# Single-head attention: a product of the Q and K weights in place of the key projection, and four PSUM banks for the items

**Profiler page.** The page is one execution under the profiler, slowest core; times in us unless marked ns, Lnnn a source line. Parts: engine busy times, 40 slices in busy tenths (PEclk is TensorE's granted clock), DMA queues, the critical chain, the costliest instruction groups (busy, mean ns, idle before and its releaser), DMA issues. The chain is left out here.

```text
span 2890.1 us, 69049 instructions
## 1 busy us (share of the span) xinstructions
PE 2571.9 (89%) x25218; PEld 1347.3 (47%) x25218; DVE 1989.6 (69%) x2310; ACT 1630.0 (56%) x2890; POOL 1726.3 (60%) x1148
## 2 busy tenths in 40 slices
PE   3699999999999999999999899999889988996989
PEld 1244444444444444444444444444334444442986
DVE  5787877878787787877878778787155555553344
ACT  1366666666666666666666666666535555544202
POOL 3377777777777777777777677777733233322230
PEclk8799999999999999999999999999999999998999
DMA  4011111010111101111011111101013333334432
GB/s 167 23 24 24 32 28 34 24 24 23 24 42 28 24 23 24 28 27 39 23 24 24 24 38 26 30 24 38 1 30 70 62 65 65 63 62 86 110 89 116
DMA packets 211832, 125.31 MB, mean 43 GB/s; under 512 B 149696, under 2 KB 182464, under 8 KB 211136
## 3 DMA queue, kind: packets, MB, share of 16 engines
q1 hardware_dynamic: 211520, 120.94, 17.7%
HBM read 28.33 MB, written 8.39 MB: 13 GB/s over the span
## 5 line engine op out<-in xcount | busy, mean ns | idle before, releaser
L437 POOL TENSOR_TENSOR pair_sum<-probs 128x1024 f32<-128x1024 f32 x512 | 1212.4, 2368 | 556.3 <-ACT probs L511 556.3
L511 ACT ACTIVATE probs<-ring_ps 128x512 f32<-128x512 f32 x2048 | 1112.1, 600 | 604.1 <-PE ring_ps L704 599.7
L849 DVE TENSOR_REDUCE part_max<-quad_ps 128x4 f32<-128x2048 f32 x512 | 1169.6, 2284 | 229.3 <-PE quad_ps L694 224.5
L704 PE MATMUL ring_ps<-q_stack,k_stack 97*128 97x256 f16 x4096 | 643.7, 278 | 7.7 <-ACT probs L511 5.9
L716 PE MATMUL avs_ps<-probs,v_keys 128*32 128x256 f32 x8224 | 561.5, 391 | 2.2 <-POOL pair_sum L437 2.2
L704 PEld LDWEIGHTS ring_ps<-q_stack,k_stack 97*128 97x128 f16 x4096 | 306.6, 98 | 390.8 <-issue 222.3
L1191 POOL TENSOR_TENSOR prob_part<-prob,prob_part 128x1024 f16<-128x1024 f32 x64 | 136.2, 2127 | 361.9 <-ACT prob_part L1245 361.9
L694 PE MATMUL quad_ps<-k_high,q_high 32*128 32x512 f16 x2048 | 209.3, 399 | 132.9 <-DVE part_max L849 91.9
L721 PE MATMUL avs_ps<-pair_sum,ones 128*32 128x256 f32 x4112 | 320.5, 384 | 0.0
L716 PEld LDWEIGHTS avs_ps<-probs,v_keys 128*32 128x32 f32 x8224 | 216.8, 110 | 205.6 <-issue 103.8
L1329 PE MATMUL s_ps<-ks,qs 128*128 128x512 f16 x768 | 184.5, 392 | 22.3 <-DVE qs L1384 22.2
(11 more groups left out here) (244 smaller groups left out, 3457.2 us busy)
## 6 DMA issues: line engine op xcount, KB each, us to landing
q_stack<-q_high SPq DMA_DIRECT2D x256, 64.0 KB, 2.0
k_stack<-k_high SPq DMA_DIRECT2D x256, 64.0 KB, 2.0
style<-style_in SPq DMA_DIRECT2D x16, 1024.0 KB, 10.0
X<-x_in SPq DMA_DIRECT2D x8, 1024.0 KB, 15.5
q_stack<-q_low SPq DMA_DIRECT2D x128, 64.0 KB, 2.0
k_stack<-k_low SPq DMA_DIRECT2D x128, 64.0 KB, 2.0
out<-X SPq DMA_DIRECT2D x8, 1024.0 KB, 4.0
probs<-w_in SPq DMA_DIRECT2D x2, 1024.0 KB, 8.6
```

The costliest lines, as they stand in the source:

```text
L437: nc.gpsimd.tensor_tensor(pair_sum[step % 2][:], probs_of[:, :, 0:QUARTER], probs_of[:, :, QUARTER:2 * QUARTER], ALU.add).then_inc(add_don ...
L511: nc.scalar.activation(probs[step % 4][:, g, :], bank_of(s, step, g, is_last(u)), ACT.Exp, scale=HEAD_SCALE).then_inc(act_free, 1)
L704: last = nc.tensor.matmul(out[:, kb * QUARTER:(kb + 1) * QUARTER], k_stack[s][0:MAX_ROW + 1, g, j * P:(j + 1) * P], q_stack[s][0:MAX_ROW + ...
L849: nc.vector.reduce_max(part_max[:, :, i, half], quad_ps[:], AX.X).then_inc(quad_free, 1)
```

**Old kernel.**

| what | value |
|---|---|
| median of 3 runs | 2887.4 us |
| the profiled execution, and its span | 2891.79 us, 2890.1 us |
| PE busy, DVE, ACT, POOL, share of the span | 89%, 69%, 56%, 60% |
| mean granted TensorE clock | 0.964 |
| first and last start of a scores matmul (L1329) | 2118.3 us, 2638.2 us |
| PE busy from 2250 to 2316 us, granted clock | 58.43 of 66.00 us, 0.99 |
| maximum of a block (L1457, DVE) | 1224 ns |
| exponential, scaling, cast of a block (L1233, L1238, L1245, ACT) | 1114, 1149, 1045 ns |
| high part of a q or k item (L1213, ACT), low part (L1384, DVE) | 683 ns, 747 ns |
| transposing DMA, issue to landing (median) | 3.1 us |

**Reference program.**

```python
h = _group_norm(x, gn_w, gn_b)
hf = h.reshape(B, C, H * W)
q = jnp.einsum('oc,bcn->bno', qw, hf) + qb
k = jnp.einsum('oc,bcn->bno', kw, hf) + kb
v = jnp.einsum('oc,bcn->bno', vw, hf) + vb
scale = C ** (-0.5)
w_ = jax.nn.softmax(jnp.einsum('bnc,bmc->bnm', q, k) * scale, axis=-1)
o = jnp.einsum('bnm,bmc->bnc', w_, v)
o = jnp.einsum('oc,bnc->bon', ow, o) + ob[None, :, None]
return x + o.reshape(B, C, H, W)
```

**Patch.** The scores are (Wq h + bq) . (Wk h + bk). The kernel now forms Wk'Wq once, on TensorE in f32, and splits the product as it did the weights; the projected queries are (Wk'Wq) h + Wk'bq, and the normalized input h is used as the keys. The k items are gone. What depends on the query alone (a term for each row) drops out of the softmax, yet is still computed ("row terms") and used in the two small operations that follow each maximum. The parts of h now have two buffers by batch, the items four PSUM banks, and the q items are spread over steps 3, 4 and 7. The host transposes two of the weights.

```diff
-    ((("k", 0), ("k", 1)), (("k", 2), ("k", 3))),
-    ((("q", 0), ("q", 1)), ()),
+    ((("q", 0),), (("q", 1),)),
+    ((("q", 2),), ()),
     ((("out", 0),), (("gn", 0), ("gn", 1))),
     ((("out", 1),), ()),
-    ((("q", 2), ("q", 3)), ()),
+    ((("q", 3),), ()),
 )
-FIRST_ITEMS = CB + 4 * CB
+FIRST_ITEMS = CB + 2 * CB
+ITEM_BANKS = 4
...
-        item_ps = ctx.enter_context(nc.psum_tensor("item_ps", [P, 2, HALF], F32))
+        item_ps = ctx.enter_context(nc.psum_tensor("item_ps", [P, ITEM_BANKS, HALF], F32))
...
+            def row_terms(e, out):
+                for i in range(BLOCKS):
+                    for k in range(CB):
+                        last = nc.tensor.matmul(out[:, i:i + 1], h_parts[e][0][:, k, i * P:(i + 1) * P],
+                                                row_weight[:, k:k + 1], start=(k == 0), stop=(k == CB - 1),
+                                                skip_group_check=True)
+                return last
...
+                    if e is not None and j == CB - 1:
+                        last = row_terms(e, out[:, 12:12 + BLOCKS])
...
                             last = nc.tensor.matmul(s_ps[i % 2][:, half, :], q_part[e][qx][:, k, at],
-                                                    k_part[e][kx][:, k, half * HALF:(half + 1) * HALF],
+                                                    h_parts[e][kx][:, k, half * HALF:(half + 1) * HALF],
...
+            for m in range(CB):
+                for k in range(CB):
+                    last = nc.tensor.matmul(s_ps[1][:, 0, m * C:(m + 1) * C], w_full[:, k, WQ + m * P:WQ + (m + 1) * P],
+                                            w_full[:, k, WK:WK + C], start=(k == 0), stop=(k == CB - 1))
+            last.then_inc(wqk_made, 1)
...
-            for x, item in enumerate([("k", j) for j in range(4)] + [("q", j) for j in range(4)]):
-                emit_item(0, 0, item, x % 2, CB + x + 1)
+            row_terms(0, s_ps[1][:, 1, 32:32 + BLOCKS]).then_inc(row_made, 1)
+            for x, item in enumerate([("q", j) for j in range(4)]):
+                emit_item(0, 0, item, (CB + x) % ITEM_BANKS, CB + x + 1)
...
-                    dve.wait_ge(max_link, done)
-                    nc.vector.tensor_scalar(neg_max[:, at], row_max[:, at], -ATT_SCALE, None,
-                                            ALU.mult).then_inc(max_made, 1)
+                    dve.wait_ge(max_link, 2 * done - 1)
+                    if i == 0:
+                        dve.wait_ge(term_made, n + 1)
+                    term = row_term[e][:, i:i + 1]
+                    nc.vector.tensor_scalar(true_max[:, at], row_max[:, at], term, ATT_SCALE, ALU.add,
+                                            ALU.mult).then_inc(max_link, 1)
+                    dve.wait_ge(max_link, 2 * done)
+                    nc.vector.scalar_tensor_tensor(out=neg_max[:, at], in0=term, scalar=ATT_SCALE, in1=true_max[:, at],
+                                                   op0=ALU.mult, op1=ALU.subtract).then_inc(max_made, 1)
```

More of the change, by code:

```diff
@@ L1038 @@
 LAST_ITEMS = len(LAST_ORDER)
-SPLIT_ITEMS = [item for item in ITEM_ORDER if item[0] in "vkq"]
-FIRST_ITEMS = CB + 4 * CB
-assert ITEMS % 2 == 0 and LAST_ITEMS % 2 == 0 and FIRST_ITEMS % 2 == 0
+SPLIT_ITEMS = [item for item in ITEM_ORDER if item[0] in "vq"]
+FIRST_ITEMS = CB + 2 * CB
+ITEM_BANKS = 4
+assert 2 * ITEMS % ITEM_BANKS == 0
 def is_last_batch(n):
@@ L1072, in single_head_layer @@
         w_full = t["shared"]
-        wqk_part = [sb(f"wqk_part{i}", [P, CB, 2 * C], F16) for i in range(2)]
+        wqk_part = [sb(f"wqk_part{i}", [P, CB, C], F16) for i in range(2)]
+        q_bias = sb("q_bias", [P, CB], F32)
+        row_weight = sb("row_weight", [P, CB], F16)
+        bias_product = sb("bias_product", [P, CB], F32)
+        row_bias = sb("row_bias", [P, 1], F32)
+        s_ones = sb("s_ones", [P, P], F32)
+        row_term = [sb(f"row_term{i}", [P, BLOCKS], F32) for i in range(2)]
+        true_max = sb("true_max", [P, 2], F32)
         wov_part = [sb(f"wov_part{i}", [P, CB, C], F16) for i in range(2)]
         bias = sb("o_bias", [P, CB], F32)
-        h_part = [sb(f"hs_part{i}", [P, CB, N], F16) for i in range(2)]
+        h_parts = [[sb(f"hs_part{e}{i}", [P, CB, N], F16) for i in range(2)] for e in range(2)]
         h_full = sb("hs_full", [P, CB, N], F32)
         q_part = [[sb(f"qs{e}{i}", [P, CB, N], F16) for i in range(2)] for e in range(2)]
-        k_part = [[sb(f"ks{e}{i}", [P, CB, N], F16) for i in range(2)] for e in range(2)]
         v_part = [[sb(f"vs{e}{i}", [P, JB, C], F16) for i in range(2)] for e in range(2)]
@@ L1097, in single_head_layer @@
         s_ps = [ctx.enter_context(nc.psum_tensor(f"s_ps{i}", [P, IH, HALF], F32)) for i in range(2)]
-        item_ps = ctx.enter_context(nc.psum_tensor("item_ps", [P, 2, HALF], F32))
-        w_copied = sem("s_w_copied")
+        item_ps = ctx.enter_context(nc.psum_tensor("item_ps", [P, ITEM_BANKS, HALF], F32))
         w_split = sem("s_w_split")
+        wqk_made = sem("wqk_made")
+        wqk_high = sem("wqk_high")
+        product_made = sem("product_made")
+        row_made = sem("row_made")
+        term_made = sem("term_made")
         wov_made = sem("wov_made")
@@ L1130, in single_head_layer, with item_bank_of @@
         END = (B - 1) * ITEMS + LAST_ITEMS + FIRST_ITEMS
+        def item_bank_of(n, e, item):
+            return (FIRST_ITEMS + e * ITEMS + item_place(n, item)) % ITEM_BANKS
         def split_count(n, item):
-            return n * len(SPLIT_ITEMS) + (4 * CB + SPLIT_ITEMS.index(item) + 1)
+            return n * len(SPLIT_ITEMS) + (2 * CB + SPLIT_ITEMS.index(item) + 1)
         def step_count(n, i):
@@ L1167, in _, with split_h @@
         def _(pool):
-            def split_h(n, k):
+            def split_h(n, e, k):
                 pool.wait_ge(h_made, n * CB + (k + 1))
-                nc.gpsimd.tensor_tensor(h_part[1][:, k, :], h_full[:, k, :], h_part[0][:, k, :],
+                nc.gpsimd.tensor_tensor(h_parts[e][1][:, k, :], h_full[:, k, :], h_parts[e][0][:, k, :],
                                         ALU.subtract).then_inc(h_split, 1)
             for k in range(CB):
-                split_h(0, k)
+                split_h(0, 0, k)
             for j in range(2):
@@ L1184, in batch @@
                     if i in (1, 2) and not is_last_batch(n):
-                        split_h(n + 1, i - 1)
+                        split_h(n + 1, 1 - e, i - 1)
                     pool.wait_ge(prob_high, step_count(n, i))
@@ L1211, in high_part @@
                     half, m = j // CB, j % CB
-                    part, b = (q_part, BQ) if what == "q" else (k_part, BK)
-                    nc.scalar.activation(part[e][0][:, m, half * HALF:(half + 1) * HALF], ps, ACT.Identity,
-                                         bias=vec[:, layer, b, m:m + 1]).then_inc(item_high, 1)
+                    nc.scalar.activation(q_part[e][0][:, m, half * HALF:(half + 1) * HALF], ps, ACT.Identity,
+                                         bias=q_bias[:, m:m + 1]).then_inc(item_high, 1)
             def step_items(n, e, items):
                 for item in items:
-                    if item[0] in "vkq":
-                        high_part(n, e if item[0] == "v" else 1 - e, item, item_place(n, item) % 2,
+                    if item[0] in "vq":
+                        high_part(n, e if item[0] == "v" else 1 - e, item, item_bank_of(n, e, item),
                                   item_count(n, item), split_count(n, item))
@@ L1223, in _ @@
                 nc.scalar.activation(credit[:, 4 + i:5 + i], gmat[:, 0:1], ACT.Exp).then_inc(exp_done, 1)
-            for x, item in enumerate([("k", j) for j in range(4)] + [("q", j) for j in range(4)]):
-                high_part(0, 0, item, x % 2, CB + x + 1, x + 1)
+            act.wait_ge(wqk_high, 3)
+            for x, item in enumerate([("q", j) for j in range(4)]):
+                high_part(0, 0, item, (CB + x) % ITEM_BANKS, CB + x + 1, x + 1)
             act.wait_ge(zero_made, 4)
@@ L1258, in item_bank @@
                 return item_ps[:, bank, :]
+            def row_terms(e, out):
[5 more added lines that the diff above has]
+                return last
             def emit_item(n, e, item, bank, count):
                 what, j = item
+                h_part = h_parts[e or 0]
                 if what == "gn":
@@ L1267, in emit_item @@
                     last = nc.tensor.matmul(out[:, 0:12], gmat[:], gn["gstat"][:, j].rearrange("p a b -> p (a b)"),
-                                            start=True, stop=True)
+                                            start=True, stop=True, skip_group_check=True)
+                    if e is not None and j == CB - 1:
+                        last = row_terms(e, out[:, 12:12 + BLOCKS])
                 elif what == "v":
@@ L1278, in emit_item @@
                                                     stop=(k == CB - 1))
-                elif what in "kq":
+                elif what == "q":
```

(88 more changed lines are left out.)

**Estimate beforehand.** TensorE was taken to bound the single-head layer. Per batch 2.6 + 1.2 + 0.7 + 0.5 - 1.3 = 3.7 us, seven times 26; last batch 1, prologue 4.5; together 31 us: 2858 us, range 2845 to 2872.

**Effect.** The edit hardly moved the run time (+0.49%).

The change made the kernel slower: 2902.9 us (2895.9 to 2906.7, 10 runs) against 2888.0 us before (2884.1 to 2894.1, 10 runs), a ratio of 1.0049 with a 95% interval of 1.0038 to 1.0060. The profiled execution after took 2904.06 us, its span is 2902.3 us (before 2891.79 and 2890.1).

The account below looks back on a forecast made before the run.

Parts of the forecast that it names:

- the seven batches: Batches that make the next one's queries: 3.7 us gained in each, seven times 26 us.
- the prologue: Ahead of the batches: four items need about 4.7 us, eight took 10.75; new work takes 1.5 back; gain 4.5 us.
- The work removed: In each batch on TensorE: four k items of six 512-column matmuls go, 5.5 us, not all off the end.
- The waits for banks: Ahead of the third k item, third v item and group sums: waits of 1.5, 1.2 and 0.7 us a batch go.
- The wait at the end of a batch: TensorE's wait before the next scores grows from 3.0 to about 3.8 us, only q3 following the last scores; gain 0.5 us.
- The new wait ahead of the first output: Steps 3 and 4 shorten, so the first output catches up with block 3's transposes: a new wait of 3 us.
- the extra small operation: Part of the estimated 3 us wait ahead of the first output, added without a size of its own.
- The clock: Over the whole kernel: the gain of 31 us is a little less if the clock dips in the new waits.
- The row-term matmuls: In each batch on TensorE: 16 added matmuls cost about 1.3 us, an estimate.
- The last batch: The batch that makes no next queries: gains 1 us.
- The strongest way to the other side: Longer waits at two places a batch halve the clock for about 10 us after each: about 2910 us; slower 0.03.

**Why the prediction was wrong.**

The prediction was 2858 us, range 2845 to 2872; measured were 2902.9 us. The main cause of the outcome is that VectorE's new operation behind each maximum, the negative maximum with two tensor inputs in SBUF, is held up while GpSimd computes the low part of the block before: up to 1.6 us in place of 0.15, twice a batch in the very chain that TensorE waits for. With only this operation put back to its one-input form the kernel took 2872.6 us, 30 us less. A second operation, a cast on VectorE in the prologue, was held 11.4 us, until GpSimd's clearing was over; moved to ScalarE alone it gave 9.6 us. Both together gave 2862.4 us. That this lies within the predicted range is in part luck: the seven batches that make the next one's queries then gained 21 us where 26 were forecast, the prologue gained 7.4 where 4.5 were, and the stages ahead of the layer and behind it, which the change does not touch, differed from before by 3.4 us less and 4.9 us more.

Point by point:

- **The work removed** was forecast at 5.5 us of matmuls a batch, and that was right: TensorE's work at full clock in the seven batches fell from 404.3 us to 365.5 with the row terms left out, which is 5.5 us a batch, and to 368.5 us with them.
- **The waits for banks** were forecast to go, 3.4 us a batch, and that was right: ahead of the third k item, the third v item and the group sums they sum to 26.1 us before and are gone after.
- **The wait at the end of a batch** was forecast to grow from 3.0 to 3.8 us. It was 5.2 us. With the one-input operation it was 3.8 us.
- **The new wait ahead of the first output** was forecast at 3 us. It was 4.8 us, and 3.4 us with the one-input operation. The step that failed is here and in the wait before: the prediction's sum for this wait is 5.4 - 4.1 + 1.4 = 2.7 us, which leaves 0.3 us for "the extra small operation", and the other wait has no term for it. It was counted by its size, and what it needs beside its own time was not asked. It read 128 numbers, and cost 1.4 us more where GpSimd was running. That GpSimd's low part overlaps the maximum of the next block was to be read in the trace of before (2311.75 to 2313.87 us against a negative maximum at 2312.11 us).
- **The clock** was allowed for only in "a little less". In the seven batches it took 28.9 us in place of 11.0. The one long wait of a batch before, 3.0 us, was followed by half clock in some batches (at 2315 us) and not in others (at 2251 us); after, both long waits of a batch, 4.8 and 5.2 us, were followed by it. With 2.6 us of filler matmuls put into each of the two waits the kernel ran 13 us faster while doing 37 us more work. 11.5 us of the 17.9 us of extra loss hang on the held-up operation too: 17.4 us were lost without it.
- **The row-term matmuls** were put at 1.3 us a batch and took 0.54 us. Leaving the row terms out altogether, operations and all, brought 2861.5 us, 41 us below after; they cancel in the softmax.
- **The prologue** was to give 4.5 us and gave nothing. The four items did take less time (first to last low part 5.1 us in place of 11.5), but started 6 us later, behind the cast. The cast is not new. The changed order of work ahead of it brought it to VectorE 0.7 us before GpSimd's first clear, beside a tensor operation of GpSimd, rather than 1.1 us into that clear, and there it ended after the last clear rather than after the first; why it was let through in the one place and not in the other is open. With the cast on ScalarE the prologue took 25.1 us, against 33.1 after and 32.5 before. The last batch was to gain 1 us and took 53.6 us in both.

Of the 33 us by which the seven batches missed (26 forecast as gained, 6.6 lost), the two waits make some 23 and the clock 18; against that, row terms and bank waits came some 8 us better than forecast. Of the 12.2 us by which the trace of after is longer than that of before, 5.6 lie in the last stage, whose code is the same; that part is not explained.

The strongest way to the other side that the prediction named was that the longer waits make the granted clock fall to half for about 10 us after each, to about 2910 us. By its own terms, 5 us lost behind each of 14 waits, it gives 2928 us. The halved clock did follow the waits, for about 4 us each time (28.9 us lost behind 14 waits), and would not by itself have made the kernel slower: without the held-up operations waits of 3.4 and 3.8 us and 21 us of lost clock remain, and the kernel is 0.9% faster than before. That the measured time is near 2910 us does not bear this rival out.

The two-input form alone, put into the kernel before, cost 47 us (2936.8 against 2889.8 us). Without the two-input form, the change was worth 15 us (2872.6 against 2887.8); with the cast moved as well, 27 us (2862.4 against 2889.8).

**What to carry to other kernels.**

A small operation in a chain that another engine waits for has to be judged by what it shares, not by its size: look in the trace for what GpSimd does at that moment. Here two forms of VectorE work were costly in such a chain, the one with two inputs in SBUF and the cast from SBUF to SBUF, and the small one-input form that gives the same value was not; a large one-input operation was held too (see below), so the count of inputs alone does not settle it. When work is taken out of a busy TensorE, look for the stretch in which it then waits for the chain it used to hide, and count the half clock behind the wait as well as the wait. A term that cancels, like these row terms in a softmax, is cheapest not computed.

**What the runs showed of the hardware.**

- A VectorE operation with two SBUF inputs of 128x1 was held until GpSimd's running operation ended (up to 1.60 us in the changed kernel, up to 1.85 us in the kernel before with this form; 0.16 us when free). This was so for each of the 45 of 64 that began beside one, in both kernels. The one-input operation of 128x1 before it was not held (0.21 us in the same moment), nor was the batch statistics operation beside a clear (2.46 us for four).
- One input is not always enough to be free of it. The normalization of h, a one-input operation of 128x1024 from SBUF to SBUF that takes 0.81 us, took 2.61 us beside GpSimd, in the kernel before; all 7 of the 32 that began beside GpSimd's operation ended 0.55 us after it:

```profile
2092.61 2.62 POOL L1170 TENSOR_TENSOR hs_part<-hs_full,hs_part 128x1024 f16<-128x1024 f32 x1 [10.40 <-DVE hs_part L123]
2093.17 2.61 DVE L123 TENSOR_SCALAR hs_part<-X,gn_small 128x1024 f16<-128x1024 f32 x1
```

- The cast in the prologue ended not behind one clear but behind all of them, 2096.59 to 2107.99 us, though between the long ones GpSimd ran operations of 0.1 us; before, it ended behind the first clear. The page "SBUF — State Buffer" of the Trainium skill, section "Who interferes with whom", lists copies and casts of VectorE among the operations that can use both port pairs and so contend with GpSimd. The trace agrees, and shows that the loser may wait for several instructions of the winner.
- TensorE's clock has two levels in these rows, 2.4 GHz (1.00) and 1.2 GHz (0.50). Behind a wait of 4.8 to 5.2 us it stood at the lower one, once TensorE was busy again, for some 4 us. With the filler a wait of 2.6 us was followed by it too (twelve scores matmuls took 4.45 us at 2312.89 us). The page "TensorE: Matmul & The Clock Gate" of the Trainium skill, section "What's actually happening", says that the gate is set by how busy the engine has been recently. The rows agree, and filler work that computes nothing made the kernel faster, by 13 us.
- The last stage, whose code is the same in all these kernels, lost 7 to 8 us to the clock in four traced executions (before, before with the two-input form, after with the one-input form, after with the cast moved) and 11 to 12 us in four others (after, after without row terms, with filler, and with both held-up operations gone), and took 251 to 254 or 255 to 257 us. It explains 5.6 of the 12.2 us between the spans of before and after. What decides it is open; no run isolated it.
